# Two graph layers with mixtures of experts on one Trainium2 core: the first layer's second half is routed as two groups of 8 tiles, and fills, gates and routing steps are placed anew

## The chip, the cores and the metric

One core of a Trainium2 chip runs the whole network in one launch. The metric is the device time of that launch in microseconds (us). The kernel before took 896.66 us (median of three runs, 893.27 to 897.0). All arithmetic is in float32.

## The reference

```python
def reference(x, adj, ...):            # x: 4096 x 128, adj: 4096 x 4096
    x = x + L0_gnn(layernorm(x), adj)  # (adj @ x + beta x) / (row sums + beta) @ kernel + bias
    x = x + L0_ffn(layernorm(x))       # layernorm again, gamma and beta, 8 experts, top 2, gelu
    x = x + L1_gnn(layernorm(x), adj)  # weights @ (x @ W + B)
    x = x + L1_ffn(layernorm(x))       # 8 experts, top 2, relu
    return x

weights = where(adj < 1, exp(-(1/adj - 1)**2 / (2 * 0.5**2)), 0)       # L1_gnn
top_vals, top_idx = top_k(logits, 2); w = softmax(top_vals)            # both ffn
y = sum over e of w[e] * (act(x @ W1[e] + b1[e]) @ W2[e] + b2[e])      # W1: 128 x 256
```

## The kernel before

The 4,096 rows are 32 tiles of 128 rows; 16 tiles are a half. Each graph layer takes two passes over the adjacency matrix, one for each half of the result, and each pass has 32 units: one tile of 128 x 2048 values (1 MB), multiplied by four matmuls of 512 columns (L1253) into four PSUM banks. Passes 1 and 2 (`p` 0 and 1) are the first layer, passes 3 and 4 the second. In the second layer each tile is first turned into weights in its slot: a mask on VectorE (L616), logarithm and exponential on ScalarE (L1094, L1096), a square on VectorE (L621), an exponential on ScalarE (L1108). 14 slots hold tiles. Ten such tiles are made during pass 1 and stored in DRAM (`sens_d`), ten more stay in slots during pass 2; the stored ones are fetched in pass 4, where every third unit is one of them.

After a graph pass its half goes through the "front": the sum leaves the banks for `AG` (`evacuate`), is brought to rows by TensorE (`graph_rows`), added to X on VectorE (`add_graph`), normalised (`front_stats`, a reciprocal root by GpSimd's power, L440, `normalise`), transposed (`turn`, `columns_out`) and multiplied by the router (`logits`, `logit_out`), in four quads of four tiles.

Then the half is routed. `choose(g)` finds the two best experts of each row in 15 small steps on VectorE, `ranks(g)` counts rows by expert in three matmuls, `place(g)` makes the position of every row, and `bias_rows(g)` the first biases by block. `gates(g)` makes the two gate values from a power that GpSimd computes (`gate_exp`, L478). GpSimd sends the rows to DRAM with indirect DMAs of 128 rows each (`send_rows`, L487, two for each tile) so that rows of one expert lie together, in blocks of 256 rows (`SL`). Blocks are padded to full size, so a group of 16 tiles has 23 blocks (`NBK`) and a group of 8 tiles 15. Padding reads zeros: `fill(i)` writes zeros over the three DRAM buffers `xs_d` beforehand, by DMAs from GpSimd.

`GROUPS` lists the groups: the halves 0, 1 and 2 are one group each, half 3 (the second half in the second layer) is two groups of 8 tiles, 99 blocks in all. A block is loaded (`rows_load`, L1133), transposed (`rows_in`, L1347; out on ScalarE or VectorE, `rows_out`, L1145, L1148, L798), multiplied up (`up`, L1366), through gelu or relu (`hidden`, L1122), down (`down`, L1378), and leaves through VectorE with its bias (`result_out`, L809) to DRAM (`results_store`). Weights of a block come by SP (`bias_load`, L371, L373), six blocks ahead at most; `experts(g)` on SP queues the last results of a group ahead of the first weights of the next. Results are gathered by GpSimd with indirect DMAs (`fetch_results`, L504) and added on VectorE (`combine_first`, `combine_second`).

The order of work is written out by hand on each engine, each engine executes in its order, and semaphores tie them. Beside the blocks of a group runs other work, placed by block number: `beside_front` puts the front and routing of the following half beside groups 0 and 2; `beside_combine` puts the first combine, its normalising and the messages of the next graph layer beside group 1; `beside_last` the last combines. On GpSimd the order is: fill 0 once pass 1 has done 28 units, powers of the first front, fills 1 and 2, gates and sends of group 0, powers of the next front, gates and sends of group 1, gathers and powers in turn, and so on; in the second layer gates and sends of group 3 stand ahead of the gates' power of group 4. The send of group 0 or 1 waits for all fills.

## Time and profile before

The profiled execution took 893.58 us, with a span of 891.9 us from the first to the last instruction, at a mean granted TensorE clock of 0.927 of full speed.

| stretch, us | what runs | TensorE busy | VectorE busy | ScalarE busy | DMA share |
|---|---|---|---|---|---|
| 120 to 130 | end of pass 1 | 6.79 of 10 | 4.55 | 7.18 | 1.01 |
| 140 to 150 | start of pass 2 | 7.85 of 10 | 5.74 | 1.65 | 1.02 |
| 303 to 328 | experts, group 0 | 22.19 of 25 | 4.64 | 13.39 | 0.67 |
| 328 to 346 | between groups 0 and 1 | 1.35 of 18 | 1.24 | 0.00 | 0.47 |
| 350 to 401 | experts, group 1 | 49.59 of 51 | 32.27 | 25.17 | 0.74 |
| 430 to 500 | pass 3 | 59.58 of 70 | 66.49 | 65.95 | 0.70 |
| 790 to 820 | experts, group 3 | 29.39 of 30 | 9.66 | 16.37 | 0.81 |
| 860 to 891.9 | last gathers and adds | 0.00 | 6.88 | 0.00 | 0.33 |

Busy time is the time in which an engine executes; the DMA share is the mean over 16 DMA engines. The chain of waits follows the work that ended last back to the start; by line, its largest shares are the graph matmuls (L1253, 21%), the row sends (L487, 8%), loads of the adjacency matrix (6%) and the expert matmuls (L1366 5%, L1378 4%). After 860 us only gathers, adds and stores are left.

### The profile page before, as it was taken

To read this page: it belongs to the slowest core of one execution; us is meant where nothing else is said; L and a number is where in the kernel's file an instruction comes from. 1 tells how busy PE (TensorE), PEld (TensorE's weight loads), DVE (VectorE), ACT (ScalarE), POOL (GpSimd) and SP (SyncE) were. 2 spreads that over 40 slices of the span, in tenths; PEclk is the share of its full clock that TensorE was granted. 3 is DMA by queue.
4 is the path that set the end of the run, shared out by engine and by line. 5 is a ranking of instruction groups with operands and counts; after the bars stand their busy time and mean duration, and the time that the engine had idled before them with its cause. 6 is when DMAs were issued, how large, how long until landed. Compare 5 with 4: busy or idle time off the path is not lost.

```text
span 891.9 us, 10527 instructions
## 1 busy us (share of the span) xinstructions
PE 739.0 (83%) x2824; PEld 444.6 (50%) x2824; DVE 522.1 (59%) x1070; ACT 514.2 (58%) x525; POOL 394.3 (44%) x334
## 2 busy tenths in 40 slices
PE   6999987999987865999689978779998783988950
PEld 2444443544457754884244433344433582876840
DVE  5465644295746511677799988799975363113331
ACT  0066761456774531456998999988798241444520
POOL 2500001148821577457688200020588217656564
PEclk9999998999999996999889989989999897889985
DMA  9999999945953564778657855547821243677761
GB/s 351 402 422 425 426 424 426 419 168 205 334 183 118 170 193 136 214 215 293 225 203 251 302 191 177 201 143 269 302 85 35 87 126 103 206 208 229 216 212 60
DMA packets 88073, 208.59 MB, mean 234 GB/s; under 512 B 13264, under 2 KB 63984, under 8 KB 71760
## 3 DMA queue, kind: packets, MB, share of 16 engines
q1 hardware_dynamic: 61632, 159.36, 50.8%
q0 software_dynamic: 10688, 25.09, 8.5%
q10 hardware_dynamic: 15696, 23.47, 7.7%
q8 instruction: 25, 0.41, 0.2%
q14 instruction: 32, 0.26, 0.1%
HBM read 165.93 MB, written 41.94 MB: 233 GB/s over the span
## 4 chain that ended last, share of the span: by engine, by line
PE 35%; DVE 15%; ACT 11%; POOL 11%; DMA 11%; issue 10%; SPq 5%; ACTq 1%; POOLq 0%; DVEq 0%
PE bank L1253 21%; POOL xs_d L487 8%; DMA slot<-in_adj_t 6%; PE bank L1366 5%; PE bank L1378 4%; ACT slot L1094 3%; ACT slot L1096 3%; ACT slot L1108 3%; DVE slot L616 3%; DVE slot L621 3%; POOL AG L504 2%; DMA w1x<-in_w1b 2%; PE bank L1312 2%; SPq L370 1%; SPq L373 1%
## 5 line engine op out<-in xcount | busy, mean ns | idle before, releaser
L1253 PE MATMUL bank<-slot,XS 128*128 128x512 f32 x1024 | 468.1, 615 | 22.4 <-ACT slot L1108 12.1
L1253 PEld LDWEIGHTS bank<-slot,XS 128*128 128x128 f32 x1024 | 198.7, 198 | 267.6 <-issue 235.7
L504 POOL DMA_INDIRECT AG<-ys_d,sli x128 | 161.6, 1263 | 70.0 <-issue 45.0
L1094 ACT ACTIVATE slot<-slot,tiny 128x2048 f32<-128x2048 f32 x64 | 127.6, 1994 | 112.7 <-DVE slot L616 112.7
L487 POOL DMA_INDIRECT xs_d<-XNR,sli x128 | 161.9, 1265 | 64.3 <-issue 37.4
L621 DVE SCALAR_TENSOR_TENSOR slot<-slot 128x2048 f32<-128x2048 f32 x64 | 146.4, 2287 | 39.7 <-ACT slot L1096 39.7
L616 DVE SCALAR_TENSOR_TENSOR slot<-slot 128x2048 f32<-128x2048 f32 x64 | 146.2, 2284 | 22.5 <-PE bank L1253 22.4
L1122 ACT ACTIVATE hT<-bank,b1s 128x256 f32<-128x256 f32 x198 | 83.1, 471 | 109.5 <-PE bank L1366 109.5
L440 POOL TENSOR_TENSOR rs<-ve,nhalf 128x4 f32<-128x4 f32 (+1 forms) x29 | 43.1, 1487 | 220.7 <-DVE ve L572 220.7
L1108 ACT ACTIVATE slot<-slot,minus 128x2048 f32<-128x2048 f32 x64 | 127.2, 1988 | 1.4 <-DVE slot L621 1.4
L1366 PE MATMUL bank<-xT,w1x 128*128 128x256 f32 x396 | 113.1, 411 | 13.8 <-DMA w1x<-in_w1b 7.4
L1096 ACT ACTIVATE slot<-slot 128x2048 f32<-128x2048 f32 x64 | 122.3, 1910 | 2.0
L1378 PE MATMUL bank<-slot,hT 128*128 x792 | 110.5, 285 | 12.8 <-DVE yb L809 10.6
L809 DVE TENSOR_TENSOR yb<-bank,b2x 128x256 f32<-128x256 f32 x99 | 41.5, 423 | 133.9 <-PE bank L1378 133.8
L1378 PEld LDWEIGHTS bank<-slot,hT 128*128 128x128 f32 x792 | 106.6, 199 | 23.8 <-issue 18.0
L1366 PEld LDWEIGHTS bank<-xT,w1x 128*128 128x128 f32 x396 | 72.3, 203 | 26.4 <-DMA w1x<-in_w1b 10.6
L1347 PE MATMUL bank<-ident,xb 128*128 128x128 f32 x198 | 41.0, 290 | 23.5 <-DMA xb<-xs_d 19.8
L1148 ACT ACTIVATE xT<-bank 128x256 f32<-128x256 f32 x53 | 20.4, 384 | 45.7 <-PE bank L1347 45.5
L1347 PEld LDWEIGHTS bank<-ident,xb 128*128 128x128 f32 x198 | 26.3, 154 | 27.3 <-DMA xb<-xs_d 24.6
L478 POOL TENSOR_TENSOR ex<-euler,dm 128x16 f32<-128x16 f32 (+1 forms) x5 | 12.1, 2410 | 63.0 <-DVE dm L704 63.0
L604 DVE SCALAR_TENSOR_TENSOR slot<-ident,btile,slot 128x128 f32<-128x128 f32 x32 | 11.1, 349 | 44.3 <-DMA slot<-in_adj_t 44.1
L1301 PE MATMUL bank<-ident,XNR 128*128 128x128 f32 x96 | 15.9, 291 | 23.0 <-DVE XNR L856 16.9
(117 smaller groups left out, 365.3 us busy)
## 6 DMA issues: line engine op xcount, KB each, us to landing
slot<-in_adj_t SPq DMA_DIRECT2D x105, 1024.0 KB, 6.3
xb<-xs_d ACTq DMA_DIRECT2D x99, 128.0 KB
ys_d<-yb SPq DMA_DIRECT2D x99, 128.0 KB
sens_d<-slot ACTq DMA_DIRECT2D x10, 1024.0 KB, 9.6
slot<-sens_d SPq DMA_DIRECT2D x10, 1024.0 KB, 4.9
w1x<-in_w1b SPq DMA_DIRECT2D x53, 128.0 KB, 3.2
w1x<-in_w1a SPq DMA_DIRECT2D x46, 128.0 KB, 4.0
xs_d<-hT POOLq DMA_DIRECT2D x2, 2816.0 KB, 24.0
```

Of the source, the lines that this page charges most:

```text
L487: pool.indirect_dma_start(out=xs_d[BUF[g]], out_offset=bass.IndirectOffsetOnAxis(ap=sli[h][:, k, j:j + 1], axis=0), in_=XNR[:, j, :], in_o ...
L504: pool.indirect_dma_start(out=YL[n % 2][:, k, j, :], out_offset=None, in_=ys_d[BUF[g]], in_offset=bass.IndirectOffsetOnAxis(ap=sli[h][:, k ...
L616: nc.vector.scalar_tensor_tensor(v, v, 1.0, v, ALU.is_lt, ALU.mult).then_inc(masked, 1)
L621: nc.vector.scalar_tensor_tensor(v, v, 2.0, v, ALU.subtract, ALU.mult).then_inc(square, 1)
L1094: nc.scalar.activation(v, v, ACT.Ln, bias=tiny[:, :]).then_inc(logged, 1)
L1096: nc.scalar.activation(v, v, ACT.Exp, scale=-1.0).then_inc(inverse, 1)
L1108: nc.scalar.activation(v, v, ACT.Exp, scale=-2.0, bias=minus2[:, :]).then_inc(f_ready, 1)
L1122: nc.scalar.activation(hT[n % 2][:, c, :], bank[:, PH[n % 2], c * SL:(c + 1) * SL], ACT.Gelu if g < 2 else ACT.Relu, bias=b1s[g % 3][:, :, ...
L1253: ins = nc.tensor.matmul(bank[:, 4 * (p % 2) + b, :], XS[:, t, :], slots[s][:, b * BK:(b + 1) * BK], start=i == 0, stop=i == T - 1)
L1347: ins = nc.tensor.transpose(bank[:, PX, s * P:(s + 1) * P], xb[n % NX][:, s, :], ident[:, :])
L1366: nc.tensor.matmul(bank[:, PH[n % 2], c * SL:(c + 1) * SL], w1x[n % NB][:, c * P:(c + 1) * P], xT[n % 2][:, :], start=True, stop=True).the ...
L1378: ins = nc.tensor.matmul(bank[:, PY[n % 2], s * D:(s + 1) * D], hT[n % 2][:, c, s * P:(s + 1) * P], W2[LAYER[g]][:, bass.ds(v + c * D, D)] ...
```

## The change

The second half of the first layer becomes two groups of 8 tiles, as half 3 is already. There are now six groups with 23, 15, 15, 23, 15 and 15 blocks, 106 in all; the groups of the second layer are 3, 4 and 5. Both new groups have their rows brought out by VectorE. The combine of the first half keeps its distance from the end of the stage, counted in blocks over both groups, and the buffers are given out anew, so that buffers 1 and 2 have 15 blocks each.

The zeros for the fills come from the last of the five result buffers instead of `hT`; the write of block 4's result waits for all fills, the second block's hidden layer no longer does. Fill 0 now stands behind the powers of the first front, fills 1 and 2 behind the sends of group 0, and each send waits for its own buffer's fill only.

Beside groups 0 and 3 the front moves forward by one to two blocks, with the first three transposes ahead of or around block 0's up; each of the two routings is placed at fixed blocks (choose 4, ranks 5, place and second choose 6, ranks 7, place 8). The gates of the second of two groups move into block 2 of the group between. In pass 4 the third half's front has one quad each tile instead of one every second tile, and the routing starts four tiles earlier. On GpSimd all gates' powers stand right ahead of their own sends, as before.

```diff
-    GROUPS = [(0, 0, HT), (1, 0, HT), (2, 0, HT), (3, 0, HT // 2), (3, HT // 2, HT // 2)]
+    GROUPS = [(0, 0, HT), (1, 0, HT // 2), (1, HT // 2, HT // 2), (2, 0, HT), (3, 0, HT // 2), (3, HT // 2, HT // 2)]
-    BUF = [0, 1, 0, 1, 2]
+    BUF = [0, 1, 2, 0, 1, 2]
-    ROWS_BY_V = (1,)
+    ROWS_BY_V = (1, 2)
...
+        zeros = yb[NY - 1][:, :, :].rearrange("p s d -> p (s d)")
...
             def send_rows(g):
                 pool.wait_ge(slots_ready, g + 1)
-                if g < 2:
-                    pool.wait_ge(filled, 16 * 6)
+                pool.wait_ge(filled[BUF[g]], 16)
...
-                n = ROOM[i] * SL * D // P
-                w = n // BK * BK
-                pool.dma_start(v[:, 0:w].rearrange("p (c d) -> p c d", d=BK),
-                               z.unsqueeze(1).to_broadcast([P, w // BK, BK])).then_inc(filled, 16)
-                pool.dma_start(v[:, w:n], z[:, 0:n - w]).then_inc(filled, 16)
+                pool.dma_start(v.rearrange("p (c d) -> p c d", d=SL),
+                               zeros.unsqueeze(1).to_broadcast([P, n // SL, SL])).then_inc(filled[i], 16)
...
-            pool.wait_ge(prod, T - 4)
-            fill(0)
             for q in range(NQ):
                 norm_power(FRONT[0], q)
+            fill(0)
+            gate_exp(0)
+            send_rows(0)
             fill(1)
             fill(2)
-            gate_exp(0)
-            send_rows(0)
             for q in range(NQ):
                 norm_power(FRONT[1], q)
             gate_exp(1)
             send_rows(1)
+            gate_exp(2)
+            send_rows(2)
...
                 if n >= NY:
                     dve.wait_ge(y_sent[n % NY], 16 * (n // NY))
+                elif n == NY - 1:
+                    for i in range(3):
+                        dve.wait_ge(filled[i], 16)
...
             def beside_front(g, i):          # VectorE
                 h = HALF_OF[g] + 1
+                if i < 2:
+                    add_graph(h, i + 2)
                 if i < 4:
-                    add_graph(h, i)
+                    front_stats(h, i)
                 if 1 <= i < 5:
-                    front_stats(h, i - 1)
-                if 2 <= i < 6:
-                    normalise("F", h, i - 2)
+                    normalise("F", h, i - 1)
+                if 3 <= i < 7:
+                    logit_out(h, i - 3)
+                if i == 4:
+                    choose(g + 1)
+                if i == 6:
+                    place(g + 1)
+                    bias_rows(g + 1)
+                    gates(g + 1)
+                    choose(g + 2)
+                if i == 8:
+                    place(g + 2)
+                    bias_rows(g + 2)
...
             def beside_last(g, i):
+                if g == 4 and i == 2:
+                    gates(5)
...
             def beside_combine(g, i):
+                if g == 1 and i == 2:
+                    gates(2)
+                i += BLK0[g] - BLK0[1] - 2
...
-                    if i == 46:
-                        choose(2)
-                    if i == 48:
-                        place(2)
-                        bias_rows(2)
-                        gates(2)
+                    if i == 42:
+                        choose(3)
+                    if i == 44:
+                        place(3)
+                        bias_rows(3)
+                        gates(3)
...
             def beside_front(g, i):          # TensorE
-                if i in (0, 1, 2):
-                    graph_rows(h, i + 1)
+                if i == 0:
+                    graph_rows(h, 3)
+                if i in (1, 2, 3, 4):
+                    turn("F", h, i - 1)
                 if i in (2, 3, 4, 5):
-                    turn("F", h, i - 2)
-                if i in (3, 4, 5, 6):
-                    logits(h, i - 3)
-                if i == 8 and h == 1:
-                    ranks(1)
-                if i == 7 and h == 3:
-                    ranks(3)
-                if i == 9 and h == 3:
-                    ranks(4)
+                    logits(h, i - 2)
+                if i == 5:
+                    ranks(g + 1)
+                if i == 7:
+                    ranks(g + 2)
```

## Rows read from the trace of the kernel before

**Rows 1.** Busy times in a stretch: length, engines, granted clock, DMA share, GB/s.

```profile
130.00:140.00 10.00, 5.69 (x14) 2.83 (x13) 0.00 (x0) 0.00 (x0) 0.00 (x0) 0.84 1.01 424
```

**Rows 2.** Timeline: start us, us, engine, line, operation, [idle before <-releaser].

```profile
140.40 0.35 DVE L604 SCALAR_TENSOR_TENSOR slot<-ident,btile,slot 128x128 f32<-128x128 f32 x1 [11.03 <-DMA slot<-in_adj_t]
```

**Rows 3.** Chain of waits around 100 us: start us, us, what.

```profile
100.12 8.89 DMA sens_d<-slot
109.03 31.35 DMA slot<-in_adj_t
```

**Rows 4.** The large fills by line: duration ns, first and last start; time to landing.

```profile
L514 POOL DMA_DIRECT2D xs_d<-hT x3: 978/1112/1127, 109.3 to 159.7; - x3
...
DMA to landing us min/median/max: 15.2/18.7/32.9
```

**Rows 5.** Timeline, downs of the first layer's groups 0 and 1.

```profile
262.98 1.15 PE L1378 MATMUL bank<-slot,hT 128*128 x8
...
301.51 1.15 PE L1378 MATMUL bank<-slot,hT 128*128 x8 [1.06 <-ACT hT L1122]
...
326.54 1.15 PE L1378 MATMUL bank<-slot,hT 128*128 x8 [0.18 <-ACT hT L1122]
...
350.28 1.06 PE L1378 MATMUL bank<-slot,hT 128*128 x4
...
399.83 1.15 PE L1378 MATMUL bank<-slot,hT 128*128 x8
```

**Rows 6.** Timeline, first and last of the 32 sends of group 1.

```profile
299.24 1.18 POOL L487 DMA_INDIRECT xs_d<-XNR,sli  x1 [4.15 <-DVE sli L767]
...
338.95 0.97 POOL L487 DMA_INDIRECT xs_d<-XNR,sli  x1 [0.30 <-issue]
```

**Rows 7.** Timeline, downs at a boundary of groups, and two neighbours in mid-group.

```profile
781.34 1.15 PE L1378 MATMUL bank<-slot,hT 128*128 x8 [0.18 <-ACT hT L1122]
...
790.42 0.85 PE L1378 MATMUL bank<-slot,hT 128*128 x3
...
797.06 1.05 PE L1378 MATMUL bank<-slot,hT 128*128 x8
...
799.04 1.05 PE L1378 MATMUL bank<-slot,hT 128*128 x8
```

**Rows 8.** Timeline, group 2: its first down, the second ranks, the eleventh down after.

```profile
704.81 1.49 PE L1378 MATMUL bank<-slot,hT 128*128 x6
...
740.27 0.43 PE L1322 MATMUL bank<-A,upper 128*128 128x64 f32 x2 [4.29 <-DVE excl L722]
...
745.71 0.49 PE L1378 MATMUL bank<-slot,hT 128*128 x3
```

**Rows 9.** Timeline, the last gates and the next down.

```profile
757.25 0.17 DVE L728 TENSOR_SCALAR sm<-ex 128x8 f32<-128x8 f32 x1 [11.90 <-POOL ex L478]
...
758.47 0.79 PE L1378 MATMUL bank<-slot,hT 128*128 x2 [10.62 <-DVE yb L809]
```

**Rows 10.** Timeline, ScalarE at the start of pass 3.

```profile
424.14 1.27 ACT L1076 ACTIVATE XNR<-X,nb,rs 128x128 f32<-128x128 f32 x3 [5.80 <-DVE nb L578]
```

**Rows 11.** ScalarE's waits from 560 to 645 (total, times, longest); page, costliest groups.

```profile
ACT slot L1094 <- DVE slot L616: 13.8, 7, 4.0
...
L1094 ACT ACTIVATE slot<-slot,tiny 128x2048 f32<-128x2048 f32 x64 | 127.6, 1994 | 112.7 <-DVE slot L616 112.7
...
L616 DVE SCALAR_TENSOR_TENSOR slot<-slot 128x2048 f32<-128x2048 f32 x64 | 146.2, 2284 | 22.5 <-PE bank L1253 22.4
```

**Rows 12.** Timeline, first and last send of group 2, the evacuation, the first up.

```profile
635.76 1.18 POOL L487 DMA_INDIRECT xs_d<-XNR,sli  x1 [7.58 <-DVE sli L767]
...
693.63 0.98 POOL L487 DMA_INDIRECT xs_d<-XNR,sli  x1 [0.30 <-issue]
...
697.80 1.09 ACT L1058 ACTIVATE AG<-bank 128x512 f32<-128x512 f32 x2 [9.72 <-issue]
...
700.83 0.77 PE L1366 MATMUL bank<-xT,w1x 128*128 128x256 f32 x1 [1.11 <-ACT xT L1148]
```

More of the change, by code:

```diff
@@ L200, in gnn_moe_two_layers @@
         consts = sem("consts")
-        filled = sem("filled")
+        filled = [sem(f"filled{i}") for i in range(3)]
         kx_ready = sem("kx_ready")
@@ L377, in results_store @@
                 n = blk_no(g, b)
-                if b == 0 and g in (2, 3):
-                    sp.wait_ge(combined, HT * (g - 1))
+                if b == 0 and g in (3, 4):
+                    sp.wait_ge(combined, HT * (g - 2))
                 sp.wait_ge(y_evac, n + 1)
@@ L416, in _ @@
             experts(1)
+            experts(2)
             for u in range(2 * T + len(kept), 4 * T):
@@ L419, in _ @@
             load_weights(1)
-            experts(2)
             experts(3)
             experts(4)
+            experts(5)
             for q in range(NQ):
@@ L932, in experts @@
                     rows_out(g, 1)
+                if g in (0, 3):
+                    add_graph(HALF_OF[g] + 1, 0)
+                    add_graph(HALF_OF[g] + 1, 1)
                 for i in range(NBK[g]):
@@ L940, in beside_front @@
                 h = HALF_OF[g] + 1
-                if 4 <= i < 8:
-                    logit_out(h, i - 4)
-                if i == 7 and h == 1:
-                    choose(1)
-                if i == 6 and h == 3:
-                    choose(3)
-                if i == 8 and h == 3:
-                    place(3)
-                    bias_rows(3)
-                    gates(3)
-                    choose(4)
+                if i < 2:
+                    add_graph(h, i + 2)
                 if i < 4:
-                    add_graph(h, i)
+                    front_stats(h, i)
                 if 1 <= i < 5:
-                    front_stats(h, i - 1)
-                if 2 <= i < 6:
-                    normalise("F", h, i - 2)
-                if i == 9 and h == 1:
-                    place(1)
-                    bias_rows(1)
-                    gates(1)
-                if i == 10 and h == 3:
-                    place(4)
-                    bias_rows(4)
-                    gates(4)
+                    normalise("F", h, i - 1)
[11 more added lines that the diff above has]
+                    bias_rows(g + 2)
             def beside_last(g, i):
-                if g == 3 and i in (8, 13):
+                if g == 4 and i == 2:
+                    gates(5)
+                if g == 4 and i in (8, 13):
                     combine_first(2, (i - 8) // 5)
                     combine_second(2, (i - 8) // 5)
-                if g == 4 and i in (3, 8):
+                if g == 5 and i in (3, 8):
                     combine_first(2, (i - 3) // 5 + 2)
                     combine_second(2, (i - 3) // 5 + 2)
-                if g == 4 and i == 13:
+                if g == 5 and i == 13:
                     combine_first(3, 0)
@@ L993, in _ @@
             experts(1, beside_combine)
+            experts(2, beside_combine)
             message_out(0, 2)
@@ L1068, in normalise @@
                 elif q == 0:
-                    for e in (0, 1):
+                    for e in (0, 1, 2):
                         act.wait_ge(x_sent[e], 16 * 2 * TILES[e])
@@ L1178, in experts @@
             def experts(g, extra):
-                if g not in (0, 2):
+                if g not in (0, 3):
                     for b in range(4):
@@ L1207, in _ @@
             experts(1, beside_combine)
+            experts(2, beside_combine)
             act.preload_act_table_set("natural_log_exp_and_others")
@@ L1223, in _ @@
             for b in range(4):
-                rows_load(2, b)
+                rows_load(3, b)
             evacuate(3)
-            experts(2, beside_front)
-            experts(3, beside_nothing)
+            experts(3, beside_front)
             experts(4, beside_nothing)
+            experts(5, beside_nothing)
         @block.tensor
@@ L1370, in down @@
                 n = blk_no(g, b)
-                if b == 0 and g in (0, 2):
+                if b == 0 and g in (0, 3):
                     pe.wait_ge(w2_in, 16 * (LAYER[g] + 1))
@@ L1440, in _ @@
             experts(1, beside_combine)
+            experts(2, beside_combine)
             pe.wait_ge(msg_done, NQ - 1)
-            pe.wait_ge(xt_ready, 2 * NBLK)
+            pe.wait_ge(xt_ready, BLK0[3])
             for i in range(T):
@@ L1453, in _ @@
             pe.wait_ge(msg_done, 2 * NQ)
-            pe.wait_ge(hid_ready, 4 * NBLK)
-            pe.wait_ge(y_evac, 2 * NBLK)
+            pe.wait_ge(hid_ready, 2 * BLK0[3])
+            pe.wait_ge(y_evac, BLK0[3])
             for i in range(T):
                 k = T + i
-                if k in (33, 35, 37, 39):
-                    graph_rows(2, (k - 33) // 2)
-                if k in (36, 38, 40, 42):
-                    turn("F", 2, (k - 36) // 2)
-                if k in (37, 39, 41, 43):
-                    logits(2, (k - 37) // 2)
-                if k == 47:
-                    ranks(2)
+                if k in (33, 34, 35, 36):
+                    graph_rows(2, k - 33)
+                if k in (37, 38, 39, 40):
+                    logits(2, k - 37)
+                if k in (36, 37, 38, 39):
+                    turn("F", 2, k - 36)
+                if k == 43:
+                    ranks(3)
                 unit(3 * T + i)
-            experts(2, beside_front)
-            experts(3, beside_nothing)
+            experts(3, beside_front)
             experts(4, beside_nothing)
+            experts(5, beside_nothing)
 def kernel(x, adj, L0_gnn_kernel, L0_gnn_bias, L0_gnn_beta, L0_ffn_gamma, L0_ffn_beta, L0_ffn_Wr, L0_ffn_br,
```

80 lines of the change are left out of this document (41 added, 39 removed).

## The prediction

> **What bounds the kernel now.** I read four views in this order. First the busy times in stretches, to find where TensorE stands still. Passes 1 and 2 of the first graph layer keep it full but for a hole between 120 and 150 us [rows 1]; in passes 3 and 4 ScalarE is the full engine; the expert stages are TensorE's again. Second the chain of waits, which names the owner of each stretch. Third the timeline inside the expert stages, where the time from one second expert matmul (the "down" of a block, line 1378) to the next tells what a block costs. Fourth the waits by engine. They show five places that the change touches:
>
> 1. The hole. VectorE, which adds the diagonal before TensorE may use a tile, waits 11.0 us for a load of the adjacency matrix [rows 2]; that load took 31.4 us to land [rows 3], with the DMA engines at a share of 1.01 and 424 GB/s, and TensorE was idle 4.3 us of the ten from 130 [rows 1]. In that stretch the first zero fill runs, issued at 109.3 [rows 4].
> 2. The first layer's expert stage. Group 0 (first half, 23 blocks) has its downs from 263.0 to 326.5; then none until 350.3, because the 32 row sends of the second half run from 299.2 to 339.0 on GpSimd. Group 1 goes from 350.3 to 399.8 [rows 5, 6].
> 3. The start of pass 3, where ScalarE waits 5.8 us for an offset [rows 10] whose reciprocal root was queued on GpSimd behind eight gathers, which in turn need the last results of group 1.
> 4. The hand-over from pass 4 to the second layer's experts: sends from 635.8 to 693.6; ScalarE, whose first row loads wait for them, evacuates its banks only at 697.8; first up at 700.8 [rows 12].
> 5. The last half's routing. VectorE waits 11.9 us, until 757.3, for the power of the last group's gates, which stands on GpSimd behind 16 sends; results aren't evacuated meanwhile and TensorE waits 10.6 [rows 9].
>
> **The change, term by term**, against the profiled execution: 893.6 us with a span of 891.9. The median shown is 896.7, 3.1 above it.
>
> *Fill out of the hole.* 23 blocks of 128 KB are 3.0 MB; at 424 GB/s that is 7.1 us of DMA time taken from the loads that VectorE waits for. The fill now follows the first half's norms, near 150. The other two fills, 4.9 MB issued by 159.7 [rows 4], ran there before and TensorE stayed full. From 150 to 256 TensorE paces everything, so what is won in the hole arrives at the experts. Bounds 0 (another limit behind it) and -9 (with the slow clock after the hole gone); I take -6.5.
>
> *Two fills behind the first sends.* 15 blocks each, 3.9 MB, are now issued when the sends of group 0 end, some 5 us before the first expert block, whose small loads they delay. At 424 GB/s they are through in 9 us. I take +2; bounds 0 and +6 (a fill among the matrix loads took 15 to 33 us [rows 4]). The fifth result buffer, which now holds the zeros, is first written at block 4, some 16 us after the first down: hidden if the fills have landed by then.
>
> *First layer, second half routed in two.* (a) Group 0 now carries two routings of eight tiles instead of one of sixteen. The second layer's first group does just that already: its first 11 intervals take 745.7 - 704.8 = 40.9 us [rows 8] against 301.5 - 263.0 = 38.5 in the first layer [rows 5]. So +2.4 at least; at most 4.3 more, the whole wait of the second ranks matmul while VectorE does place, bias, gates and choose in one piece [rows 8]. I take about the middle, +4.3, and +1 for more blocks that lie beside sends: +5.3. (b) The 16 sends of group 1 start some 8 us earlier and cost 1.28 us each (39.7/31, [rows 6]); even from 299 they would end by 320, before group 0 does. So 350.3 - 326.5 = 23.7 us becomes a plain group boundary. The second layer has one: from the last down of a group at 781.3 to the next group's first at 790.4, 9.1 us [rows 7], since SP queues the new group's weights behind the old one's results. -14.6. (c) 15 + 15 blocks replace 23. Before, 22 intervals took 49.6 us, 2.25 each [rows 5]; an undisturbed one takes 1.98 [rows 7], so 6.0 us were the combine's transposes and messages, which stay. After: 28 x 1.98 + 6.0 + one more boundary of 9.1 = 70.5, so +21.0 (22.7 at 2.25 each). Sum of the stage: 5.3 - 14.6 + 21.0 = **+11.7**. The split alone costs time: what it removes is less than seven blocks and a boundary. Bounds +7 (group 0 doesn't grow) and +16.
>
> *Pass 3 starts with its gathers done.* The second half's first gathers need group 1's results only, in DRAM a whole group earlier, so they no longer stand before the reciprocal root: -5.8 [rows 10]. Bounds 0 (VectorE is next and eats it) and -6.
>
> *Third half's front squeezed.* The same VectorE work falls on fewer tiles. ScalarE already waits 13.8 us for masks there [rows 11]. A generated tile takes ScalarE three passes of up to 1.99 us, 5.9 in all, and VectorE two of 2.28, 4.6 [rows 11]; the slack of 1.3 is what hides the front. The routing ends four positions earlier, some 2.7 generated tiles (the others are fetched): 2.7 x 1.3 = +3.5. Bounds 0 and +7.
>
> *Hand-over.* Sends start some 12 us sooner, near 623, and take the same 58 us (1.87 each, [rows 12]): over by 681. The last bank is complete about when the last send is issued now, 694, so ScalarE can evacuate then instead of at 697.8, and the first up follows near 696.5, with the clock up. The transposes newly put before it cost 0.6 us each. -4.5, bounds 0 and -7.
>
> A rule of the Trainium skill speaks against this term: "GPSIMD Engine Reference", Specifications, says that GpSimd's SBUF interfaces are shared with VectorE, whose two-input operations get in its way. This trace agrees: 1.87 us a send beside the masks of 2,048 columns, 1.28 among the experts [rows 6, 12]. The moved sends lie wholly beside masks; were each slowed to 2.2, they would end at 693 and the term would be 0.
>
> *Last gates moved into the next group.* Group 5's power is no longer waited for inside group 3. From the eleventh down after the first, 745.7, to the last, 781.3, are 35.6 us for 11 intervals [rows 7, 8]; at 1.98 each and 1 us for late weights they are 22.8: -12.8, of which 10.6 is the wait itself and the rest the slow clock after it. What is late next: nothing. The sends of group 4 end near 750, those of group 5 near 771; their groups start near 765 and 802. That the routing ends some 5 us earlier decides nothing then. Bounds -10 and -14. From the end of group 3 on (two groups, then the gathers and adds to 892) nothing is shortened.
>
> **Sum:** -6.5 + 2 + 11.7 - 5.8 + 3.5 - 4.5 - 12.8 = -12.4, so 881.2 by the profiled execution. Half of the 3.1 up to the median on top: **882.5 us**.
>
> **Rivals.** (A) *Hole and pass 3 don't pay.* The late load waited for its slot behind a sensitivity being stored, 8.9 us in the chain [rows 3], and in pass 3 VectorE binds. Then 881.2 + 6.5 + 5.8 = 893.5, or 895 with the median's share: no change. For it: that store, and ScalarE's waits for masks [rows 11]. Against: 31.4 us to land is a full queue, not a late issue. Chance 0.13. (B) *Fills land late.* Block 4's result now waits for all three fills, with the front and the next routing queued behind it on VectorE, and TensorE behind them two blocks on. It decides from a landing about 27 us after issue. The fills before took 15.2 to 32.9 us [rows 4]; 32.9 costs 6, twice that, 66 us (their pieces are halved to 1 KB), costs 39. At 45 us it costs 18: 900, slower than before. Against: after 256 the matrix loads are over. Chance 0.07. (C) *More than thought*: the second ranks wait hidden, no slow clock in the hand-over or the hole: 872. Chance 0.12. (D) The forecast: 0.68, its own range 875 to 891.
>
> By the skill's "DMA: Bandwidth & Descriptors", SWDGE vs HWDGE vs iDMA, every DMA engine takes turns between its queues, so a fill among matrix loads gets a share and alone nearly all. The trace agrees: among the matrix loads a fill of 3.0 MB needed up to 32.9 us where the whole rate, 424 GB/s, would need 7 [rows 1, 4]. It makes B unlikely.
>
> No change is within 0.5% of 896.7, so 892.2 to 901.1, about what a measurement of this kernel can tell. Faster: C and D with a few cases of A, 0.81. Same: 0.13. Slower: 0.06, nearly all of B. The range for 8 in 10: 872 to 892.
>
> **What would show it.** TensorE's busy time from 120 to 150 up by some 6 us, and no fill before 140. Downs in the first layer in three runs of 23, 15 and 15 with both boundaries near 9 us. No wait of ScalarE on the offset at the start of pass 3. ScalarE's wait for masks in the third half's front up by some 3. Its evacuation right at the end of pass 4. No wait of VectorE on the power beyond 1 us in the second layer. It is wrong if group 1 or 4 has to wait for rows, if VectorE stands at block 4, or if the hole stays.

## The result and the profile after

The changed kernel took 882.54 us (median of 4, 880.18 to 883.11), the kernel before beside it 894.96 us (893.24 to 897.0): a ratio of 0.9855, 95% interval 0.9822 to 0.9889. The profiled execution took 883.07 us with a span of 880.7 at a mean granted clock of 0.939; before it was 893.58, 891.9 and 0.927. The prediction said 882.5, faster. Its total holds; several of its terms do not, and their errors cancel. Of all executions behind the medians of this document one was in a slow state, 874.6 us in experiment 7; without it that median is 868.16 and not 868.64.

The table cuts both spans at the same events. "Predicted" is the term of the prediction for that stretch.

| stretch, us | before | after | difference | predicted |
|---|---|---|---|---|
| start to the expert stage's first graph_rows (end of pass 2) | 256.2 | 244.2 | -12.0 | -6.5 |
| to the first down | 6.8 | 13.5 | +6.7 | +2 |
| group 0, first to last down | 63.6 | 65.8 | +2.2 | +5.3 |
| boundary to the second half's first down | 23.7 | 10.1 | -13.7 | -14.6 |
| second half, first to last down | 49.6 | 71.8 | +22.3 | +21.0 |
| to pass 3, and pass 3 | 153.4 | 149.1 | -4.3 | -5.8 |
| pass 4 to half 3's first graph_rows | 141.1 | 145.1 | +4.0 | +3.5 |
| hand-over to the first down | 10.5 | 5.6 | -4.8 | -4.5 |
| group of 23 blocks, first to last down | 76.5 | 62.7 | -13.9 | -12.8 |
| the rest | 110.6 | 112.9 | +2.3 | 0 |
| sum | | | -11.2 | -12.4 |

Busy times in stretches of the kernel after (length, then PE, PEld, DVE, ACT, POOL, granted clock, DMA share, GB/s), at the place of [rows 1]:

```profile
120.00:130.00 10.00, 10.00 (x30) 4.78 (x29) 4.65 (x6) 7.37 (x6) 0.00 (x0) 1.00 1.01 426
130.00:140.00 10.00, 8.41 (x32) 4.51 (x32) 6.15 (x34) 1.65 (x4) 2.04 (x2) 1.00 1.02 426
140.00:150.00 10.00, 10.00 (x39) 5.35 (x37) 5.23 (x31) 5.50 (x14) 3.45 (x3) 1.00 1.01 419
170.00:180.00 10.00, 10.00 (x29) 4.85 (x28) 8.52 (x21) 5.82 (x3) 0.85 (x2) 1.00 0.33 111
240.00:250.00 10.00, 5.54 (x21) 2.95 (x19) 4.21 (x8) 5.46 (x5) 1.70 (x2) 0.91 0.93 314
250.00:260.00 10.00, 8.60 (x50) 7.43 (x49) 4.43 (x22) 3.52 (x8) 0.54 (x1) 0.75 0.64 234
```

From 130 to 140 TensorE is now busy 8.4 of 10 where it was busy 5.7, at full clock where it was 0.84. A new slow place has come at 240 to 260: busy 5.5 of 10, the DMA engines at 0.93 and the clock at 0.75 behind it. The chain of waits of the kernel after (start, duration, what) still has the load of [rows 3], ten us shorter:

```profile
109.18 21.47 DMA slot<-in_adj_t
```

Timeline of the kernel after (start, duration, engine, line, operation, [idle before <-releaser]), the start of the first layer's expert stage:

```profile
243.08 3.37 ACTq L1135 DMA_DIRECT2D xb<-xs_d  x4
...
244.19 1.05 PE L1280 MATMUL bank<-Kx,AG 128*128 128x129 f32 x8
...
246.55 1.09 ACT L1062 ACTIVATE AG<-bank 128x512 f32<-128x512 f32 x2 [2.98 <-issue]
...
249.70 0.69 PE L1351 MATMUL bank<-ident,xb 128*128 128x128 f32 x2 [4.46 <-DMA xb<-xs_d]
...
257.65 1.05 PE L1382 MATMUL bank<-slot,hT 128*128 x8
```

ScalarE takes 3.4 us to issue the first four row loads, so its evacuation comes 3.0 us late; TensorE then waits 4.5 us for the first rows. In the kernel before the same issues took 1.8 us, and the evacuation came at 255.9, ahead of the first graph_rows at 256.2:

```profile
253.99 1.77 ACTq L1133 DMA_DIRECT2D xb<-xs_d  x4
...
256.18 1.05 PE L1276 MATMUL bank<-Kx,AG 128*128 128x129 f32 x8
```

Further on in the kernel after, last down of group 0, first and last of the second half, ScalarE's wait for the offset in pass 3 and its longest for a mask in pass 4 (to be set beside [rows 5, 10, 11]):

```profile
323.41 1.15 PE L1382 MATMUL bank<-slot,hT 128*128 x8 [0.18 <-ACT hT L1124]
...
333.50 1.92 PE L1382 MATMUL bank<-slot,hT 128*128 x8
...
405.31 1.15 PE L1382 MATMUL bank<-slot,hT 128*128 x8 [0.18 <-ACT hT L1124]
...
425.70 1.65 ACT L1080 ACTIVATE XNR<-X,nb,rs 128x128 f32<-128x128 f32 x4 [2.43 <-DVE nb L577]
...
595.70 2.00 ACT L1098 ACTIVATE slot<-slot,tiny 128x2048 f32<-128x2048 f32 x1 [5.87 <-DVE slot L615]
```

The hand-over (to be set beside [rows 12]), with the first down of the 23 blocks, then their last down and the next group's first (beside [rows 7 to 9]):

```profile
625.73 1.18 POOL L488 DMA_INDIRECT xs_d<-XNR,sli  x1 [7.56 <-DVE sli L766]
...
688.35 0.98 POOL L488 DMA_INDIRECT xs_d<-XNR,sli  x1 [0.30 <-issue]
...
698.90 0.60 ACT L1062 ACTIVATE AG<-bank 128x512 f32<-128x512 f32 x1 [3.96 <-PE bank L1257]
...
705.14 1.05 PE L1382 MATMUL bank<-slot,hT 128*128 x8
...
767.79 1.15 PE L1382 MATMUL bank<-slot,hT 128*128 x8 [0.18 <-ACT hT L1124]
...
777.21 1.08 PE L1382 MATMUL bank<-slot,hT 128*128 x8
```

ScalarE no longer stands behind its row loads but waits for TensorE's last bank. The wait of 10.6 us before a down of [rows 9] is gone.

### The profile page after: what moved, and what is told of

It reads as the page before. It is cut to its first block, busy times and chain, and to the rows that moved or that the text cites. A ratio compares the mean times of both kernels' runs of the same rounds, so it can differ in the third digit from the quotient of the medians.

```text
span 880.7 us, 10971 instructions
## 1 busy us (share of the span) xinstructions
PE 747.7 (85%) x2928; PEld 457.0 (52%) x2928; DVE 533.3 (61%) x1120; ACT 520.2 (59%) x539; POOL 390.4 (44%) x332
## 4 chain that ended last, share of the span: by engine, by line
PE 32%; ACT 19%; issue 12%; DVE 12%; DMA 12%; POOL 9%; SPq 2%; ACTq 0%; POOLq 0%; DVEq 0%
PE bank L1257 17%; POOL AG L505 8%; ACT slot L1098 6%; ACT slot L1100 6%; ACT slot L1112 6%; PE bank L1370 6%; DMA slot<-in_adj_t 5%; PE bank L1382 4%; DMA w1x<-in_w1b 3%; DVE slot L615 2%; DVE slot L620 2%; PE bank L1316 2%; DMA xb<-xs_d 2%; PE bank L1351 1%; DVE st L563 1%
## 5 line engine op out<-in xcount | busy, mean ns | idle before, releaser
L1257 PE MATMUL bank<-slot,XS 128*128 128x512 f32 x1024 | 461.7, 608 | 22.5 <-ACT slot L1112 11.4
L488 POOL DMA_INDIRECT xs_d<-XNR,sli x128 | 167.1, 1305 | 70.3 <-issue 37.0
L505 POOL DMA_INDIRECT AG<-ys_d,sli x128 | 155.3, 1213 | 55.2 <-issue 38.1
L615 DVE SCALAR_TENSOR_TENSOR slot<-slot 128x2048 f32<-128x2048 f32 x64 | 146.2, 2284 | 22.1 <-PE bank L1257 22.1
L1124 ACT ACTIVATE hT<-bank,b1s 128x256 f32<-128x256 f32 x212 | 89.0, 471 | 111.8 <-PE bank L1370 111.8
L1370 PE MATMUL bank<-xT,w1x 128*128 128x256 f32 x424 | 120.8, 410 | 16.7 <-DMA w1x<-in_w1b 7.8
L811 DVE TENSOR_TENSOR yb<-bank,b2x 128x256 f32<-128x256 f32 x106 | 44.7, 424 | 137.5 <-PE bank L1382 134.4
L1382 PEld LDWEIGHTS bank<-slot,hT 128*128 128x128 f32 x848 | 114.1, 199 | 11.2 <-issue 5.1
L1382 PE MATMUL bank<-slot,hT 128*128 x848 | 117.6, 283 | 1.1 <-ACT hT L1124 1.1
L1370 PEld LDWEIGHTS bank<-xT,w1x 128*128 128x128 f32 x424 | 77.7, 204 | 29.5 <-DMA w1x<-in_w1b 11.4
L480 POOL TENSOR_TENSOR ex<-euler,dm 128x8 f32<-128x8 f32 (+1 forms) x6 | 12.5, 2079 | 57.9 <-DVE dm L703 57.8
```

The lines of the kernel that those rows point to most:

```text
L488: pool.indirect_dma_start(out=xs_d[BUF[g]], out_offset=bass.IndirectOffsetOnAxis(ap=sli[h][:, k, j:j + 1], axis=0), in_=XNR[:, j, :], in_o ...
L505: pool.indirect_dma_start(out=YL[n % 2][:, k, j, :], out_offset=None, in_=ys_d[BUF[g]], in_offset=bass.IndirectOffsetOnAxis(ap=sli[h][:, k ...
L615: nc.vector.scalar_tensor_tensor(v, v, 1.0, v, ALU.is_lt, ALU.mult).then_inc(masked, 1)
L1124: nc.scalar.activation(hT[n % 2][:, c, :], bank[:, PH[n % 2], c * SL:(c + 1) * SL], ACT.Gelu if LAYER[g] == 0 else ACT.Relu, bias=b1s[g % ...
L1257: ins = nc.tensor.matmul(bank[:, 4 * (p % 2) + b, :], XS[:, t, :], slots[s][:, b * BK:(b + 1) * BK], start=i == 0, stop=i == T - 1)
L1370: nc.tensor.matmul(bank[:, PH[n % 2], c * SL:(c + 1) * SL], w1x[n % NB][:, c * P:(c + 1) * P], xT[n % 2][:, :], start=True, stop=True).the ...
```

## The experiments

Each run was timed in five rounds beside the kernel before, whose own median was 895.91 us beside experiments 1 to 4, 894.87 beside 5 to 7 and 892.93 beside 8 to 10. "Median" is the run's time. The ratio is to the kernel before, with its 95% interval in brackets; it is not the quotient of the two medians and differs from it by up to 0.4%. Spans are those of one profiled execution each.

**1. Fills 1 and 2 ahead of the sends.** From the kernel after:

```diff
             fill(0)
             gate_exp(0)
-            send_rows(0)
             fill(1)
             fill(2)
+            send_rows(0)
```

> The kernel after, with fills 1 and 2 issued before the first sends instead of behind them (GpSimd has nothing to do between gate_exp(0) at 167.5 and the first send at 179.5, and the DMA share at 170 to 180 is 0.33). Theory (the fills behind the sends cost the start of group 0): the first xb loads no longer share the queues with 2 fills, the wait of 4.46 us of the first rows_in goes below 1, and the stretch from the first graph_rows of the expert stage to the first down falls from 13.46 to about 7.5; the time falls from 882.5 to about 876.5. Rival (the stretch is long because PE's order of graph_rows and rows_in was changed, and ScalarE's evacuation came late): the stretch stays between 12 and 14 and the time at 882 +- 1.

Measured: median 878.35 us, ratio 0.9822 (0.9786 to 0.9857); span 874.2, 6.5 below the kernel after. Timeline of this run:

```profile
243.57 1.05 PE L1280 MATMUL bank<-Kx,AG 128*128 128x129 f32 x8
...
246.39 0.41 PE L1351 MATMUL bank<-ident,xb 128*128 128x128 f32 x2 [1.54 <-ACT xT L1147]
...
251.34 1.05 PE L1382 MATMUL bank<-slot,hT 128*128 x8
```

The stretch fell from 13.5 to 7.8 us, and the second rows_in waits for ScalarE's xT, no longer for a load. From 243 to 251 the DMA share is 0.33. So the fills behind the sends did cost 5.7 us there. The medians alone (878.35 and 882.54) can't carry this, as the intervals of the two ratios overlap; the verdict rests on the trace. The same edit on top of experiment 4 moved the median by 5.7 (experiment 6), again with overlapping intervals, and the first down to the same 251.3.

**2. Fill 0 alone moved**, from the kernel before:

```diff
-            pool.wait_ge(prod, T - 4)
-            fill(0)
             for q in range(NQ):
                 norm_power(FRONT[0], q)
+            fill(0)
             fill(1)
```

> The kernel before, with only the first layer's fill 0 moved behind the four norm powers (fills 1 and 2 directly behind it, as they were). Theory 1 (my forecast's mechanism alone: the wait for the matrix loads loses fill 0's traffic, 6.5 us): the end of pass 2 moves from 256.2 to about 249.7, the time from 895 to 888.5. Theory 2 (the whole 12.0 us of the kernel after came from the loads of 100 to 184 being rid of all three fills): here the three fills still stand beside the loads of 158 to 184, so part of the 12 is missing, and the end of pass 2 comes at 249 to 251. If the end comes at 244 as in the kernel after, fill 0's place alone explains all 12, and fills 1 and 2 cost nothing beside the loads: then 883.

Measured: median 890.37, ratio 0.9942 (0.9925 to 0.9958). Timeline of this run, first send, last send, end of pass 2, evacuation, first down:

```profile
187.08 2.29 POOL L487 DMA_INDIRECT xs_d<-XNR,sli  x1 [13.57 <-DMA xs_d<-hT]
...
245.89 0.97 POOL L487 DMA_INDIRECT xs_d<-XNR,sli  x1 [0.30 <-issue]
...
247.30 1.05 PE L1275 MATMUL bank<-Kx,AG 128*128 128x129 f32 x8
...
251.65 1.09 ACT L1057 ACTIVATE AG<-bank 128x512 f32<-128x512 f32 x2 [4.88 <-issue]
...
260.23 1.05 PE L1377 MATMUL bank<-slot,hT 128*128 x8
```

The end of pass 2 came at 247.3: 8.9 us earlier, more than either theory gave (249 to 251), and 3.1 later than in the kernel after. Theory 2 looks confirmed by that, but isn't: most of the 3.1 us are older than the first fill (experiment 10). Only 2.8 of the 8.9 us reached the first down, and in the profiled execution, the slowest of its six (894.32 us), nothing reached the end: its span is 892.4. The first send had waited for the fills (13.6 us idle, released by a fill's landing), so the sends ended almost with pass 2 and the row loads behind them held ScalarE up by 4.9 us.

**3. The last gates moved alone**, from the kernel before: `gates(4)` taken out of block 10 of group 2 and put at block 2 of group 3.

> The kernel before, with only the gates of the last group moved from block 10 of group 2 into block 2 of group 3. Theory: VectorE's queue loses the wait for GpSimd's exponential, which stands behind the sends of group 3 (PE's wait of 10.62 at 758.47): the 23 blocks of group 2 fall from 76.5 to 63 to 65 us, the time from 895 to 882 to 884. Rival (the fill of place, bias and ranks around it is what fills the stretch, and the sends' end at group 3 is what counts): the 23 blocks fall by less than 5 us, or the boundary to group 3 grows by what they gain, and the time stays over 889. The tail behind the 23 blocks, 110.6 before and 112.9 in the kernel after: if it is 112.5 or more here, the longer tail belongs to the gates' new place or the earlier start of the sends; if it stays 110.6, it comes from another part.

Measured: median 884.64, ratio 0.9887 (0.986 to 0.9913). The 23 blocks took 64.2 us, first to last down, where they took 76.5:

```profile
736.90 0.16 DVE L728 TENSOR_SCALAR sm<-ex 128x8 f32<-128x8 f32 x1
...
744.70 1.27 PE L1379 MATMUL bank<-slot,hT 128*128 x8
...
770.36 1.15 PE L1379 MATMUL bank<-slot,hT 128*128 x8 [0.18 <-ACT hT L1123]
```

The gates of the group before (the DVE row) wait for nothing, and downs follow from 744.7 on without the stop. One line moved is worth 11 us by the medians, and the boundary behind it doesn't take the 12.3 us back: it stayed near 9. The span fell by 9.9, as the stages ahead took 1.3 us longer in this execution and the rest behind took 111.6 us where it took 110.6. That lies between the two values that I had named, so it decides nothing on the longer tail.

**4. The second half of the first layer not split**, from the kernel after:

```diff
-    GROUPS = [(0, 0, HT), (1, 0, HT // 2), (1, HT // 2, HT // 2), (2, 0, HT), ...]
+    GROUPS = [(0, 0, HT), (1, 0, HT), (2, 0, HT), ...]
-    BUF = [0, 1, 2, 0, 1, 2]
+    BUF = [0, 1, 0, 1, 2]
-    ROWS_BY_V = (1, 2)
+    ROWS_BY_V = (1,)
```

with group 1's choose at block 6, ranks at 7, place, bias and gates at 8 of group 0, and all else of the change kept.

> The kernel after, with the first layer's second half as one group of 16 tiles (23 blocks) again; everything else of the change stays (fills, faster start of each front, second layer's groups, pass 4's denser front). Theory (the split costs 5 blocks more, two more gather boundaries' worth of work and gets back only part of it): the stage from the first down of layer 1 to the last falls from 147.7 by about 12.6 to 135, the wait of 2.43 at pass 3's start goes back to 5.8 and costs up to 4.4, the time falls from 882.5 to 874.5 (870 to 879). Rival (the split pays for itself: the wait for the sends at the boundary of groups 0 and 1, 23.7 us in the kernel before, comes back in full, 13.7 more than after, and more than the 5 blocks cost): the boundary is again 22 to 24 us and the time is 882 or more.

Measured: median 875.22, ratio 0.9759 (0.9735 to 0.9784), clear of the kernel after. Downs of this run, group 0's first and last and group 1's first; first product of pass 3; the offset's wait:

```profile
260.38 1.05 PE L1381 MATMUL bank<-slot,hT 128*128 x8
...
323.70 1.15 PE L1381 MATMUL bank<-slot,hT 128*128 x8 [0.18 <-ACT hT L1125]
...
345.32 1.20 PE L1381 MATMUL bank<-slot,hT 128*128 x8
...
397.18 3.27 PE L1256 MATMUL bank<-slot,XS 128*128 128x512 f32 x7 [0.78 <-DVE XS L870]
...
418.65 1.65 ACT L1081 ACTIVATE XNR<-X,nb,rs 128x128 f32<-128x128 f32 x4 [5.78 <-DVE nb L574]
```

The boundary is 21.6 us again, as the rival said, but the stage from the first down to pass 3 takes 136.8 us where the split one takes 149.9. Pass 3 is 4.1 longer (the wait of 5.8 is back) and the start of group 0 was 2.7 longer. So the split costs 13.1 us in its stage and gives back 4.1, 9.0 in sum; the medians are 7.3 apart. Beside the place of fills 1 and 2 (experiment 1), it is the part of the change that made the kernel slower.

**5. Pass 4's front in its old places**, from the kernel after (quads at 34, 36, 38, 40; choose 46, place 48; ranks 47).

> The kernel after, with pass 4's front in its old places (a quad each second unit, choose at 46, place at 48, ranks at 47). Theory (the denser front costs VectorE's share of pass 4 and buys the hand-over): the stretch from ScalarE's evacuation to the first graph_rows of half 3 falls from 145.1 by about 4 to 141, ScalarE's waits for masks from 19.8 to about 14; the last send of group 3 moves from 688.4 to about 697 and the hand-over to the first down grows from 5.6 to about 10.5. Net +0.8: 882 to 884. Rival (pass 4 is longer in the kernel after for another reason, such as the clock or the loads): the stretch stays at 144 or more and the time comes to 887.

Measured: median 883.6, ratio 0.9886 (0.9858 to 0.9914): the same time. Pass 4 took 139.5 us instead of 145.1, the hand-over 13.1 instead of 5.6. ScalarE's waits for masks from 553 to 700 in this run (total, times, longest; the kernel after has 19.8, 7, 5.9):

```profile
ACT slot L1098 <- DVE slot L615: 14.2, 7, 3.7
```

Two costs changed hands, 5.6 against 7.4, each a little larger than I had put it. The rival falls.

**6. Experiments 1 and 4 together.**

> The kernel after with both edits that paid alone: fills 1 and 2 ahead of the first sends (-4.2 by the medians, -6.5 by the profiled runs) and the first layer's second half as one group (-7.3, -5.5). Theory (independent places: the first sits at the start of group 0, the second from group 1 on): the first down at 251 to 252, the last down of layer 1 at 386, the time at 869 to 871. Rival (the two overlap: with the first group's blocks 8 us earlier, the sends of group 1 are the limit and the boundary takes the gain): the boundary grows from 22.8 towards 28 and the time stays at 874 or more.

Measured: median 869.55, ratio 0.9728 (0.9698 to 0.9758), span 864.3. First down 251.3, first product of pass 3 at 389.3; the boundary grew from 21.6 to 23.7 us (313.5 to 337.1), so the sends of group 1 take part of the gain as the rival has it, 2 us of it. The rest adds up.

**7. And pass 4's front between the two spacings**, quads at 34, 35, 37, 38, choose 44, place 46.

> As the kernel with both edits, and pass 4's front between the two spacings (quads at 34, 35, 37, 38, choose at 44, place at 46, ranks at 45). Theory: the last send of the half's first group comes at most 6 us before the end of pass 4 instead of 11, still soon enough for the first xb loads; pass 4 gets back 1.5 to 2.5 of the 4.0 us, the hand-over stays at 5 to 7: the time 1 to 2 us under the kernel with both edits. Rival (the waits for masks come with the number of routing instructions and not with their spacing): pass 4 unchanged, the time the same within 0.5, or longer if the hand-over grows.

Measured: median 868.64, ratio 0.9713 (0.9678 to 0.9749). Pass 4 took 140.2 us instead of 144.4, the hand-over 5.5, both as good as the better of its neighbours. ScalarE's waits from 539 to 690, first in experiment 6:

```profile
ACT slot L1099 <- DVE slot L612: 19.2, 6, 5.9
```

and here:

```profile
ACT slot L1099 <- DVE slot L612: 13.1, 5, 4.6
```

The trace shows 4.2 us; the medians, 0.9 apart with executions of experiment 6 from 866 to 875 and of this kernel from 861 to 869, can't tell the two kernels apart.

**8. One power ahead of eight gathers**, from experiment 7:

```diff
             norm_power(COMB[0], 2)
-            fetch_results(1, 0)
             norm_power(COMB[0], 3)
+            fetch_results(1, 0)
```

> As the kernel with one group of 16 tiles, early fills and middle spacing, and on GpSimd norm_power(COMB[0], 3) ahead of fetch_results(1, 0) instead of behind it. Theory (ScalarE's wait of 5.79 us at the start of pass 3 is for the power that stands behind 8 gathers; the split's gain in pass 3 was only that these came later): the wait falls to about 2.4, what the kernel after shows, pass 3 from 150.8 by about 3.4 to 147.4, the time by about 3. Rival (the gathers come later by the power's 1 us and everything behind them too, or another wait of ScalarE takes its place): pass 3 within 1 us of 150.8.

Measured: median 863.07, ratio 0.9631 (0.9593 to 0.967). The wait fell as forecast:

```profile
407.60 1.65 ACT L1081 ACTIVATE XNR<-X,nb,rs 128x128 f32<-128x128 f32 x4 [2.43 <-DVE nb L574]
```

Pass 3 took 148.0 us from its first product to its evacuation, 2.8 less. The intervals of experiments 7 and 8 just don't overlap (0.9678 and up, 0.967 and down). The medians fell by 5.6, more than the trace shows, and they come from different sessions, so only the 2.8 us are put down to the edit.

**9. The offset ahead of the square**, from experiment 8:

```diff
+                if k == NE + 1:
+                    offset(COMB[0], 3)
                 if k + 1 < len(SENS):
                     squared(k + 1)
-                if k == NE + 1:
-                    offset(COMB[0], 3)
```

> As the one with the power first, and on VectorE offset(COMB[0], 3) ahead of squared(k + 1) instead of behind it. Theory (the 2.4 us that are left of the wait are VectorE's squared, which itself stands waiting for ScalarE's inverse): the wait of ScalarE's normalise goes to nothing and pass 3 falls by another 2.4 to about 145. Rival (ScalarE then meets the next wait, for the mask or for the squared tile that is now later): pass 3 falls by less than 1 us.

Measured: median 859.39, ratio 0.96 (0.9564 to 0.9636). The same instruction has no wait left:

```profile
405.27 1.63 ACT L1081 ACTIVATE XNR<-X,nb,rs 128x128 f32<-128x128 f32 x4
```

Pass 3 took 146.2 us, 1.8 less. The intervals of experiments 8 and 9 overlap, so this step too rests on the trace. This is the version to keep: one group of 16 tiles, fills ahead of the sends, and these placings take 4.0% off the kernel before by the ratios, where the change took 1.5%.

It still has a cost that experiment 7 didn't have. End of pass 4, ScalarE's evacuation and the first down in this run:

```profile
675.45 0.60 PE L1281 MATMUL bank<-ident,AG 128*128 128x128 f32 x4
...
679.31 1.08 ACT L1063 ACTIVATE AG<-bank 128x512 f32<-128x512 f32 x2 [8.41 <-issue]
...
687.29 1.49 PE L1381 MATMUL bank<-slot,hT 128*128 x8
```

The last send started at 673.8, only 1.6 us before the end of pass 4, where it started 4.6 before in experiment 7, so ScalarE again stands behind its row loads and the hand-over took 11.8 us instead of 5.5 (11.4 in experiment 8). In the profiled execution this takes back more than the 4.6 us that pass 3 has gained since experiment 7: the spans of experiments 8 and 9, 864.0 and 863.6, lie above its 859.6. Those two profiled executions are the slowest of their kernels, the one of experiment 7 the fastest of its own; whether all executions have the long hand-over was not measured. The denser front of experiment 6 on this kernel was not tried.

**10. The fills alone**, from the kernel before: fill 0 behind the powers, fills 1 and 2 between `gate_exp(0)` and `send_rows(0)`, one transfer and one semaphore each.

> The kernel before with the fills alone changed: fill 0 behind the four norm powers, fills 1 and 2 behind gate_exp(0) and ahead of the first sends, one transfer each, each send_rows waiting for its own fill. Theory (the first product of the hole, 12.0 us, comes from the fills being out of the loads' way, and nothing else of the change): the end of pass 2 moves from 256.2 to 244 +- 1 (with fill 0 alone behind the powers it came to 247.3), the first down from 263.0 to 251 to 253, the time from 895 to 883 to 885. Rival (part of the 12 us comes from the other edits, such as the one transfer more or less or PE's order): the end of pass 2 stays at 247 or later, the time at 887 or more.

Measured: median 884.17, ratio 0.989 (0.9855 to 0.9925). The end of pass 2 and the first down:

```profile
244.03 1.05 PE L1272 MATMUL bank<-Kx,AG 128*128 128x129 f32 x8
...
251.09 1.15 PE L1374 MATMUL bank<-slot,hT 128*128 x8
```

Both come 12 us earlier than before: when fills 1 and 2 don't stand behind the sends, all that is won in the hole arrives. The rival, an end of pass 2 at 247 or later, falls. How much of it are the fills? Marks for that are VectorE's additions of a diagonal, one of which lies near 110 us, ahead of the hole (111.30 before, 109.97 here, 111.48 in the kernel after). From it to the end of pass 2 it was 144.9 us before, 134.1 here and 132.7 in the kernel after. So the fills' places explain 10.8 of the 12.2 us by which the kernel after is shorter there; another 1.3 here came from an earlier start of this execution. The missing 1.4 is of the size of scatter: experiments 8 and 9, whose code is the same up to pass 3, have 135.8 and 132.7.

These marks also settle what the 3.3 us between experiments 2 (247.3) and 10 (244.0) are. The same addition in both, experiment 2 first, and then one near the end of pass 2:

```profile
147.96 0.35 DVE L603 SCALAR_TENSOR_TENSOR slot<-ident,btile,slot 128x128 f32<-128x128 f32 x1
144.69 0.34 DVE L599 SCALAR_TENSOR_TENSOR slot<-ident,btile,slot 128x128 f32<-128x128 f32 x1
...
218.70 0.35 DVE L603 SCALAR_TENSOR_TENSOR slot<-ident,btile,slot 128x128 f32<-128x128 f32 x1 [3.30 <-DMA slot<-in_adj_t]
215.59 0.35 DVE L599 SCALAR_TENSOR_TENSOR slot<-ident,btile,slot 128x128 f32<-128x128 f32 x1 [3.34 <-DMA slot<-in_adj_t]
```

Experiment 2 was 3.3 us behind at 148.0, before its first fill was issued (149.1), and 3.1 behind at 218.7, after all three had landed among the matrix loads. The distance is older than the fills, 1.4 us from before the hole and the rest in it. Against the kernel after, which has only fill 0 there, the two additions are 2.8 and 3.2 us behind, so fills 1 and 2 cost at most 0.4 us; TensorE was busy 10.00 us in each ten from 140 to 190.

## Why the prediction was right or wrong

*Hole.* Right mechanism, term too small: 12.0 us where -6.5 was taken and -9 was the bound (experiments 2 and 10, with the fills alone changed, gave 8.9 and, from the mark near 110 us, 10.8). The sum counted the fill's bytes at 424 GB/s and left the clock out of the value. The rows show both; here the stretch of the kernel before behind that of [rows 1]:

```profile
140.00:150.00 10.00, 7.85 (x25) 5.04 (x26) 5.74 (x32) 1.65 (x4) 2.14 (x2) 0.66 1.02 428
```

and of experiment 2:

```profile
130.00:140.00 10.00, 6.63 (x19) 3.75 (x18) 5.43 (x31) 1.11 (x3) 2.03 (x2) 0.83 1.01 427
140.00:150.00 10.00, 10.00 (x40) 5.65 (x39) 5.95 (x33) 4.11 (x11) 2.95 (x3) 1.00 1.01 419
```

TensorE's idle time from 120 to 150 was 3.2 + 4.3 + 2.2 = 9.7 us before (6.79, 5.69 and 7.85 busy), 1.6 after: 8.1. And before, its busy time there ran at a granted clock of 0.84 and 0.66, the higher of two levels (2.4 GHz) for a part only: 0.16 x 5.7 + 0.34 x 7.9 = 3.6 us lost. 8.1 + 3.6 = 11.7. Experiment 2 closes it in the same way: idle 3.4 and 0.17 x 6.6 lost, which gives 6.3 + 2.5 = 8.8 against 8.9 measured. These are estimates from the rows shown. By the same estimate experiment 10, idle 2.9 us and with no slow clock, gives 6.8 + 3.6 = 10.4 against 10.8. That the other two fills cost nothing where TensorE stays full was right within 0.4 us: so little did experiment 2, with all three fills among the matrix loads, lose to the kernel after from 148.0 to 218.7 (experiment 10).

*Fills behind the sends.* Wrong in size, and over its bound of 6: 6.7, of which experiment 1 takes back 5.7. The step that failed was "some 5 us before the first block, through in 9": they were issued 4 to 5 us before the end of pass 2, landed 10.6 and 15.7 us after their issue, and held up not only the row loads but also ScalarE, on whose queue issuing those loads took 3.4 instead of 1.8 us ahead of the evacuation; TensorE's clock then fell to 0.75. The bound itself had been drawn from fills, not from what stood behind them. Rival B, with a stall at block 4, did not happen: the fills had landed by about 256, and block 4's result was written at 276.6. The rule of the Trainium skill that the prediction had drawn on here, in "DMA: Bandwidth & Descriptors", SWDGE vs HWDGE vs iDMA, lets the engines take turns between queues; I had applied it to the fills and not to the small row loads, which had to share those turns: the 4.5 us of TensorE's wait, gone in experiment 1.

*The first layer's split.* The mechanism and the sign were right, +11.7 predicted and +10.8 measured from first down to last (group 0 +2.2 where I had +5.3: the wait of the second ranks was 2.65 us, where the second layer's is 4.29 [rows 8]; the boundary and the 30 blocks within 1.3 each). Experiment 4 confirms from the other side what the prediction said of it, that it costs time.

*Pass 3.* -4.3 instead of -5.8. "No wait on the offset" was wrong: 2.4 us were left. Experiment 8 shows that the root, once ahead of the gathers, leaves just these, and experiment 9 that they are VectorE's order: the offset stood behind a square that itself waited for ScalarE. I had named VectorE only as a bound, and not looked up what stood ahead of the offset in its queue.

*Pass 4 and hand-over.* +3.5 and -4.5 predicted, +4.0 and -4.8 measured; experiment 5 shows that they are one trade, worth nothing in sum. ScalarE's waits for masks grew by 6.0 (13.8 to 19.8), twice the 3 that was named as a sign. The prediction weighed a rule of the Trainium skill, "GPSIMD Engine Reference", Specifications, that VectorE's two-input operations get in the way of GpSimd's SBUF access. The sends beside the denser front took (688.35 - 625.73)/31 = 2.02 us each against 1.87 before and 1.90 in experiment 5, where only the front's spacing is the old one: slower, as the rule has it, by 0.12 to 0.15 and not the 0.33 that would have taken the gain.

*Last gates.* -12.8 predicted, -13.9 measured, and alone 12.3 in experiment 3.

*The rest.* Nothing was expected, +2.3 came. This stretch is the same code in all runs but for the gates, and took between 109.9 and 112.9 us: 112.6 in experiment 4 and 110.3 in experiment 6, which differ only in places far ahead of it. So it is scatter of single executions (waits for block weights of 1 to 3 us at group starts and inside), and no one cause is shown.

So the total held by chance: -5.5 us in the hole and -3.1 in group 0 against +4.7 at the fills, +2.2 at the second half and its boundary, +2.3 in the rest and +1.5 in pass 3. Luck came in a second time: by the profiled executions the change took 10.5 us and not 12.4, and the median of the kernel after lies 0.5 below its profiled execution, where 1.3 above it had been added.

## What to carry to other kernels

Price a piece of background traffic by what the waiting engine loses, its idle time and the slow clock behind it, and not by its bytes; then look for a stretch where the queue is idle and the issuing engine too (here 170 to 180), instead of behind the work it once disturbed. Splitting a group to hide its sends pays only if the padding blocks it adds cost less than the gap it closes: here 7 more blocks and a boundary against 13.7 us. Where a wait goes by moving one queue's order, read what stands ahead of the released step on the next engine before booking the whole wait. And when a stage gets shorter, look again at what had ended just in time beside it, as the sends of experiments 8 and 9.

## What the runs showed of the hardware

Four things that I had not expected. Issuing four row loads took ScalarE 3.4 us while two fills filled the DMA engines (a share of 0.93), 4.1 and 4.4 in experiments 4 and 5 with the fills in the same place, and 1.8 in the kernel before and in experiments 1, 2 and 10. Three fills issued from 149 to 154 among matrix loads left TensorE busy 10.00 us in each ten from 150 to 190, though the last of them landed 32.7 us after its issue (experiment 2). A hole in which TensorE idled 9.7 us cost an estimated 3.6 more in slow clock: 0.84 and then 0.66 in the twenty us in which it idled and came back to work. The hole also scatters: experiments 8 and 9, with the same code there, were at a granted clock of 0.83 and 1.00 from 130 to 140, and 3.1 us apart from the mark near 110 us to the end of pass 2. And over the last 110 us, the same code but for the gates, the profiled executions differed by up to 3 us, so terms of that size need medians of several runs or a wait that is seen to go.
